# A three-layer interaction network with an MLP: the last tiles of layers 1 and 2 cut to half height and paired on TensorE

## The chip, the cores and the metric

The kernel runs on one NeuronCore of a Trainium2 chip. The metric is the device time of one execution in microseconds (us), lower is better. The time before is 1278.39 us, the median of 3 runs.

## The reference

1024 samples have 39 fields, each an embedding of D = 16 numbers gathered from a table. On these a compressed interaction network of three layers works, and its sums go through a small MLP to one number per sample. Everything is float32.

```
x: [batch, 39, 16]         h = x
for layer i in 0, 1, 2:    Wr = W_i as [39, h.shape[1], 128]
    out = relu(einsum('bfd,bgd,fgs->bsd', x, h, Wr) + b_i)      # 128 maps per sample and d
    layers 0, 1:  h, direct = out[:, :64], out[:, 64:]          # 64 maps go on, 64 are kept
    layer 2:      direct = out
z = sum over d of the concatenated directs                      # 64 + 64 + 128 = 256
y = relu(relu([z, dense] @ W_top1 + b1) @ W_top2 + b2) @ W_top3 # 272 -> 512 -> 256 -> 1
```

So for each column (sample, d) a layer multiplies every field f with every map g of the layer before and takes 128 weighted sums over all pairs (f, g).

## The kernel before

The batch is cut into 32 chunks (`CHUNKS`) of 32 samples, each 16 x 32 = 512 columns (`N`). In each chunk the pairs (f, g) lie on the partitions: a tile is 128 pairs x 512 columns, its products are made elementwise and then multiplied on TensorE by a 128 x 128 weight tile into one PSUM bank (`acc[c % 2]`), where all tiles of a layer add up.

Layer 0 uses the symmetry of x with x and has 7 tiles of 120 rows. Layers 1 and 2 have 20 tiles each of 128 rows: the 64 maps stand twice on the partitions in PSUM (`hb`), once straight (half 0) and once turned by 32 rows (half 1), and `xa` holds four fields, each broadcast to 32 rows (row block q has field 10 q + tile). So tiles 0 to 9 with half 0 and tiles 0 to 9 with half 1 cover 40 fields x 64 maps. Field 39 doesn't exist: its ids point to a row of zeros behind the tables, and its weights are zero.

There are three ways to multiply a tile, set by the kind of its `Op(kind, layer, half, tile0, tiles)` (lines 55 to 74; an op is one to three tiles handled by one instruction per engine):

- "plain": VectorE makes the product `zp` (line 449), TensorE multiplies it in float32 (line 557; the trace shows two multiplies a tile).
- "pool": VectorE makes the product `zs` (line 454), ScalarE casts it to the high part `zh` (line 671), GpSimd subtracts to get the low part `zl` (line 382), and TensorE does three multiplies a tile in fp32r: low weights x high, high x low, high x high (lines 568 to 570).
- "dve": the same with the product `zd` in PSUM (line 459) and the subtraction on VectorE (line 466).

A chunk has 19 plain tiles and 28 split ones. The maps of the next layer are written by ScalarE from `acc` to `hb` (lines 695 to 715, a ring of three banks). The sums over d are two reductions on VectorE (lines 481 and 488).

The order on each engine is written out by hand, one loop body per step `c` (lines 493 to 519 for VectorE, 602 to 628 for TensorE, 761 to 789 for ScalarE, 397 to 408 for GpSimd), and work of chunks c - 1, c, c + 1 and c + 2 is interleaved. On TensorE a step goes: P3(c) of layer 1, layer 0 of c + 1, then layer 2 of c (D5, F4, F5, P4, P5, D4, D6, P6) with the two transposes of gathered rows for c + 2 (line 533), then layer 1 of c + 1 (D1, F1, P1, P2, D2, F2, D3). Rings couple the engines: `zp` has 3 buffers, `zs` 2, `zh`/`zl` 4. From step 8 on a step also holds a piece of the MLP, between layer 0's FC and FA or behind P5 (lines 586 to 597): four pieces for the first MLP layer, two for the second, one for the third. The first matmul of a first-layer piece (L586) has the 16 dense features as its rows, the next two (L587, L588) have 128 rows, all with 224 columns.

SP stores the transposed x to DRAM (`x_rows`) and loads it back in the layouts of layer 0 (`lx`, `ly`) and layers 1 and 2 (`xa`, two buffers), once VectorE has made all products of the layer that read the buffer (`products_done`).

Of the kernel before, what the change touches and what calls it, by code (L numbers as in the profile page):

```python
# [10 lines left out]
ALU = mybir.AluOpType  # L11
# [3 lines left out]
P = 128  # L15
FIELDS = 39
FP = 40
# [26 lines left out]
FIRST = TILES // 2  # L44


class Op:

    def __init__(self, kind, layer, half, tile0, tiles):
# [3 lines left out]
D0 = Op("dve", 0, 0, 0, 2)  # L55
FA = Op("plain", 0, 0, 2, 1)
FB = Op("plain", 0, 0, 3, 3)
FC = Op("plain", 0, 0, 6, 1)
P1 = Op("pool", 1, 0, 0, 3)
D1 = Op("dve", 1, 0, 3, 2)  # L60
P2 = Op("pool", 1, 0, 5, 3)
F1 = Op("plain", 1, 0, 8, 2)
D2 = Op("dve", 1, 1, 0, 2)
P3 = Op("pool", 1, 1, 2, 3)
D3 = Op("dve", 1, 1, 5, 2)
F2 = Op("plain", 1, 1, 7, 3)
F4 = Op("plain", 2, 0, 0, 2)
P4 = Op("pool", 2, 0, 2, 3)
D4 = Op("dve", 2, 0, 5, 2)
D5 = Op("plain", 2, 0, 7, 3)  # L70
P5 = Op("pool", 2, 1, 0, 3)
P6 = Op("pool", 2, 1, 3, 3)
D6 = Op("plain", 2, 1, 6, 2)
F5 = Op("plain", 2, 1, 8, 2)
L0_UV = {D0: (1, 1), FA: (0, 0), FB: (0, 1), FC: (1, 3)}


PRODUCTS = ((D2, 0), (F2, 0), (P3, 0), (D3, 0), (FC, 1), (D0, 1), (FA, 1), (FB, 1), (P4, 0), (F4, 0), (D5, 0),
            (D4, 0), (P5, 0), (F5, 0), (P6, 0), (D6, 0), (D1, 1), (P1, 1), (F1, 1), (P2, 1))
CASTS = ((P1, 0), (P2, 0), (D2, 0), (P3, 0), (D3, 0), (D0, 1), (P4, 0), (P5, 0), (D4, 0), (P6, 0), (D1, 1))  # L80
POOL_LOWS = ((P6, -1), (P1, 0), (P2, 0), (P3, 0), (P4, 0), (P5, 0))
DVE_LOWS = ((D2, 0), (D3, 0), (D0, 1), (D4, 0), (D1, 1))
MATMULS = ((P3, 0), (FC, 1), (FA, 1), (FB, 1), (D0, 1), (D5, 0), (F4, 0), (F5, 0), (P4, 0), (P5, 0), (D4, 0),
           (D6, 0), (P6, 0), (D1, 1), (F1, 1), (P1, 1), (P2, 1), (D2, 1), (F2, 1), (D3, 1))
# [7 lines left out]
SPLITS = [sum(op.tiles for op in ops if op.kind != "plain") for ops in LAYER_OPS]  # L92
# [4 lines left out]
def weight_places(ops):  # L97

    places, split, plain = {}, 0, 0
    for op in ops:  # L100
        if op.kind == "plain":
            places[op], plain = plain, plain + op.tiles
        else:
            places[op], split = split, split + op.tiles
# [24 lines left out]
POOL_NO = numbered(PRODUCTS, ("pool",))  # L129
DVE_NO = numbered(PRODUCTS, ("dve",))  # L130
# [3 lines left out]
USED_NO = numbered(MATMULS, ("plain", "pool", "dve"))  # L134
# [4 lines left out]
PLAIN_RING, POOL_RING, SPLIT_RING, ACC_RING, HB_RING = 3, 2, 4, 2, 3  # L139
# [724 lines left out]
```

## Time and profile before

| | |
|---|---|
| median of 3 runs (lowest, highest) | 1278.39 us (1277.80, 1278.89) |
| profiled execution, its own time | 1278.98 us |
| its span in the trace | 1277.2 us |
| TensorE busy | 1216.6 us, 95%, 4188 matmuls |
| TensorE weight loads busy | 776.4 us, 61% |
| VectorE busy | 1129.9 us, 88%, 869 instructions |
| ScalarE busy | 774.3 us, 61% |
| GpSimd busy | 1009.3 us, 79% |
| mean granted clock of TensorE | 0.995 |

How to read it: PE is TensorE's multiplies, PEld its weight loads, DVE VectorE, ACT ScalarE, POOL GpSimd, SP SyncE. L557 is line 557 of the kernel. Matmuls are pipelined, so the duration of one (0.59 us for a pass of a plain tile) is longer than the distance from its start to the start of the next (0.43 us); the chain of waits shows the latter. "issue" as a releaser means that the engine waited for nothing that the trace shows.

### The profile page before, as it was taken

To read this page: it belongs to the slowest core of one execution; us is meant where nothing else is said; L and a number is where in the kernel's file an instruction comes from. 1 tells how busy PE (TensorE), PEld (TensorE's weight loads), DVE (VectorE), ACT (ScalarE), POOL (GpSimd) and SP (SyncE) were. 2 spreads that over 40 slices of the span, in tenths; PEclk is the share of its full clock that TensorE was granted. 3 is DMA by queue.
4 is the path that set the end of the run, shared out by engine and by line. 5 is a ranking of instruction groups with operands and counts; after the bars stand their busy time and mean duration, and the time that the engine had idled before them with its cause. 6 is when DMAs were issued, how large, how long until landed. Compare 5 with 4: busy or idle time off the path is not lost.

```text
span 1277.2 us, 12917 instructions
## 1 busy us (share of the span) xinstructions
PE 1216.6 (95%) x4188; PEld 776.4 (61%) x4188; DVE 1129.9 (88%) x869; ACT 774.3 (61%) x903; POOL 1009.3 (79%) x519
## 2 busy tenths in 40 slices
PE   0599999999999999999999999999999999999988
PEld 0266666666666666666666666666666666666555
DVE  1599999999999999999999999999999998998963
ACT  1366566676655667665657766566766565675652
POOL 7588888888888888888888888888888888883543
PEclk9899999999999999999999999999999999999998
DMA  6775666655566665556765555666545667554400
GB/s 164 154 152 105 123 136 133 116 102 106 107 119 132 134 119 98 100 105 122 136 134 109 93 109 103 131 136 126 107 95 100 119 133 133 116 105 97 87 0 1
DMA packets 79214, 143.63 MB, mean 112 GB/s; under 512 B 45474, under 2 KB 50842, under 8 KB 74923
## 3 DMA queue, kind: packets, MB, share of 16 engines
q1 hardware_dynamic: 68019, 139.62, 54.5%
q0 software_dynamic: 10240, 2.64, 2.2%
q10 hardware_dynamic: 888, 0.55, 0.3%
q8 instruction: 33, 0.54, 0.2%
q14 instruction: 34, 0.28, 0.1%
HBM read 138.50 MB, written 4.26 MB: 112 GB/s over the span
## 4 chain that ended last, share of the span: by engine, by line
PE 73%; ACT 2%; POOL 1%; issue 1%; DVE 0%; ACTq 0%
PE acc L557 32%; PE acc L568 13%; PE acc L569 13%; PE acc L570 13%; POOL zl L382 1%; ACT hb L674 1%; PE misc L592 1%; PE misc L587 1%; PE misc L586 1%; ACT zh L671 1%; PE misc L588 0%; PE misc L533 0%; PE misc L596 0%; ACT r L674 0%; DVE zp L449 0%
## 5 line engine op out<-in xcount | busy, mean ns | idle before, releaser
L382 POOL TENSOR_TENSOR zl<-zs,zh 128x1536 fp32r<-128x1536 f32 x192 | 670.3, 3499 | 160.6 <-ACT zh L671 159.7
L557 PE MATMUL acc<-zp,wp 128*128 128x512 f32 (+1 forms) x1216 | 565.9, 600 | 29.1 <-DVE zp L449 19.5
L568 PE MATMUL acc<-zh,ws 128*128 128x512 f32 (+1 forms) x896 | 419.2, 468 | 9.6 <-DVE zl L466 7.5
L372 POOL DMA_INDIRECT xg<-in_table,index x320 | 337.4, 1055 | 84.2 <-issue 79.2
L557 PEld LDWEIGHTS acc<-zp,wp 128*128 128x128 f32 (+1 forms) x1216 | 229.3, 192 | 242.8 <-issue 211.6
L569 PE MATMUL acc<-zl,ws 128*128 128x512 f32 (+1 forms) x896 | 354.6, 396 | 0.0
L570 PE MATMUL acc<-zh,ws 128*128 128x512 f32 (+1 forms) x896 | 354.2, 395 | 0.0
L454 DVE TENSOR_TENSOR zs<-xa,hb 128x1536 f32<-128x1536 f32 x192 | 335.9, 1749 | 19.8 <-issue 19.2
L671 ACT CAST zh<-zs 128x1536 fp32r<-128x1536 f32 x192 | 283.0, 1474 | 111.5 <-DVE zs L454 110.8
L674 ACT ACTIVATE hb<-acc,bias 32x512 f32<-32x512 f32 (+1 forms) x384 | 248.5, 647 | 148.4 <-PE acc L570 133.9
L671 ACT CAST zh<-zd 128x1024 fp32r<-128x1024 f32 (+1 forms) x160 | 162.2, 1014 | 198.9 <-DVE zd L459 152.9
L449 DVE TENSOR_TENSOR zp<-xa,hb 128x1024 f32<-128x1024 f32 x192 | 264.7, 1393 | 1.4 <-PE acc L557 1.4
L466 DVE TENSOR_TENSOR zl<-zd,zh 128x1024 fp32r<-128x1024 f32 (+1 forms) x160 | 195.5, 1222 | 59.9 <-ACT zh L671 59.4
L568 PEld LDWEIGHTS acc<-zh,ws 128*128 128x128 f32 (+1 forms) x896 | 168.8, 188 | 83.0 <-issue 45.8
L569 PEld LDWEIGHTS acc<-zl,ws 128*128 128x128 f32 (+1 forms) x896 | 168.9, 188 | 71.1 <-issue 37.8
L570 PEld LDWEIGHTS acc<-zh,ws 128*128 128x128 f32 (+1 forms) x896 | 168.7, 188 | 41.0
L459 DVE TENSOR_TENSOR zd<-xa,hb 128x1024 f32<-128x1024 f32 x128 | 156.8, 1225 | 13.2 <-issue 9.0
L449 DVE TENSOR_TENSOR zp<-lx,ly 120x512 f32<-120x512 f32 (+1 forms) x96 | 123.1, 1310 | 14.8 <-DMA lx<-x_rows 13.0
L674 ACT ACTIVATE r<-acc,bias 64x512 f32<-64x512 f32 (+1 forms) x96 | 65.6, 683 | 13.1 <-PE acc L570 12.0
L488 DVE TENSOR_REDUCE sum<-r 128x32 f32<-128x512 f32 x32 | 33.4, 1044 | 10.5 <-ACT r L674 10.5
L459 DVE TENSOR_TENSOR zd<-lx,ly 120x1024 f32<-120x1024 f32 x32 | 39.1, 1221 | 0.0
L481 DVE TENSOR_REDUCE sum<-r 128x32 f32<-128x512 f32 x32 | 33.0, 1030 | 0.0
(50 smaller groups left out, 147.2 us busy)
## 6 DMA issues: line engine op xcount, KB each, us to landing
xa<-x_rows SPq DMA_DIRECT2D x124, 640.0 KB, 17.4
ly<-x_rows SPq DMA_DIRECT2D x93, 320.0 KB
lx<-x_rows SPq DMA_DIRECT2D x93, 160.0 KB
xg<-in_table,index POOLq DMA_INDIRECT x320, 5.3
x_rows<-xt SPq DMA_DIRECT2D x64, 40.0 KB, 1.7
xa<-x_rows SPq DMA_DIRECT2D x8, 320.0 KB, 7.4
wt<-in_wt SPq DMA_DIRECT2D x2, 512.0 KB, 23.0
xa<-in_w SPq DMA_DIRECT2D x1, 960.0 KB, 6.9
```

The source lines that it names most:

```text
L372: nc.gpsimd.indirect_dma_start(xg[:, c % K, m, :], None, io["table"], bass.IndirectOffsetOnAxis(index[:, c, m:m + 1].bitcast(U32), 0)).the ...
L382: nc.gpsimd.tensor_tensor(zl[:, slot, 0:op.tiles], zs[:, POOL_NO[op, c] % POOL_RING, 0:op.tiles], zh[:, slot, 0:op.tiles].bitcast(F32), AL ...
L449: nc.vector.tensor_tensor(zp[0:rows, n % PLAIN_RING, 0:op.tiles], a, b, ALU.mult).then_inc(plain_ready, 1)
L454: nc.vector.tensor_tensor(zs[0:rows, n % POOL_RING, 0:op.tiles], a, b, ALU.mult).then_inc(split_product, 1)
L459: nc.vector.tensor_tensor(zd[0:rows, 0:op.tiles], a, b, ALU.mult).then_inc(split_product, 1)
L466: nc.vector.tensor_tensor(zl[0:rows, slot, 0:op.tiles], zd[0:rows, 0:op.tiles], zh[0:rows, slot, 0:op.tiles].bitcast(F32), ALU.subtract).t ...
L557: last = nc.tensor.matmul(out, wp[layer][:, at + j, :], zp[0:rows, n % PLAIN_RING, j, :], start=(first and j == 0), stop=(final and j == o ...
L568: nc.tensor.matmul(out, low, zhj, start=(first and j == 0), stop=False)
L569: nc.tensor.matmul(out, high, zlj, start=False, stop=False)
L570: last = nc.tensor.matmul(out, high, zhj, start=False, stop=(final and j == op.tiles - 1))
L671: nc.scalar.copy(zh[0:rows, n % SPLIT_RING, 0:op.tiles], src).then_inc(high_ready, 1)
L674: return nc.scalar.activation(out, src[rows, :], ACT.Relu, bias=bias[rows, col:col + 1])
```

## The change

It does four things.

- All ops are renamed by layer (D0 becomes D0a, F4 F2a, D5 F2b, ...) and the tiles are dealt out to them anew; the kinds, tile counts and places of the ops stay as they were, but for F1 (now F1a) and F5 (now F2c), which have one tile instead of two.
- A new kind "half" has one op in layer 1 (`E1`, tile 9 of half 0) and one in layer 2 (`E2`, tile 9 of half 1). It uses 64 rows. Field 39 becomes a second copy of field 29 (`TWIN`): the ids and table starts of field 29 are gathered for it, and in layers 1 and 2 the weights too. So the full tile 9 of the one half covers both halves of the maps for field 29, and the other tile 9 needs only fields 9 and 19, its lower 64 rows.
- VectorE makes the half product from the lower rows of `xa` and `hb` into `zx`, on its lower rows for layer 1 and on its upper rows for layer 2; TensorE multiplies it, in float32 like a plain tile, with the same rows of `wx`. E2(c) and E1(c + 1) follow each other in TensorE's queue, behind D1a(c + 1).
- The weights `wp1` and `wp2` are one tile smaller each, and `wx` is loaded behind them.

The diff without the renamed lines of GpSimd and ScalarE and without declarations:

```diff
+TWIN, TWIN_OF = 39, 29
-FC = Op("plain", 0, 0, 6, 1)
+F0a = Op("plain", 0, 0, 0, 1)
...
-F1 = Op("plain", 1, 0, 8, 2)
+F1a = Op("plain", 1, 0, 5, 1)
...
-D3 = Op("dve", 1, 1, 5, 2)
+D1c = Op("dve", 1, 1, 8, 2)
+E1 = Op("half", 1, 0, 9, 1)
...
-F5 = Op("plain", 2, 1, 8, 2)
+F2c = Op("plain", 2, 1, 3, 1)
...
+E2 = Op("half", 2, 1, 9, 1)
...
-L0_UV = {D0: (1, 1), FA: (0, 0), FB: (0, 1), FC: (1, 3)}
+L0_UV = {F0a: (1, 1), D0a: (1, 2), F0b: (0, 0), F0c: (0, 1)}
...
+        low_rows, high_rows = slice(0, H), slice(H, S)
+        HALF_ROWS = (None, low_rows, high_rows)
+
+        def half_of(c, op):
+
+            return zx[HALF_ROWS[op.layer], (c + op.layer) % HALF_RING, :]
...
+                    elif op.kind == "half":
+                        sp.wait_ge(half_ready, HALF_NO[op, c] + 1)
...
+            sp.dma_start(wx[:], io["wx"]).then_inc(wx_loaded, 16)
...
+                if op.kind == "half":
+                    if c >= HALF_RING:
+                        dve.wait_ge(used, USED_NO[op, c - HALF_RING] + 1)
+                    nc.vector.tensor_tensor(half_of(c, op), xa[low_rows, c % 2, op.tile0, :],
+                                            hb[HB_NO[op.layer, c, op.half] % HB_RING][low_rows, :], ALU.mult).then_inc(half_ready, 1)
+                    return
...
-                product(c, P5)
-                product(c, F5)
-                product(c, P6)
-                low(c, D4)
-                product(c, D6)
-                product(c + 1, D1)
-                product(c + 1, P1)
-                product(c + 1, F1)
-                low(c + 1, D1)
-                product(c + 1, P2)
+                product(c, P2b)
+                product(c, F2c)
+                product(c, P2c)
+                low(c, D2a)
+                product(c, F2d)
+                product(c, E2)
+                product(c + 1, D1a)
+                product(c + 1, P1a)
+                product(c + 1, E1)
+                product(c + 1, F1a)
+                low(c + 1, D1a)
+                product(c + 1, P1b)
...
+                if op.kind == "half":
+                    if c == 0:
+                        pe.wait_ge(wx_loaded, 16)
+                    pe.wait_ge(half_ready, HALF_NO[op, c] + 1)
+                    last = nc.tensor.matmul(out, wx[HALF_ROWS[layer], :], half_of(c, op), start=first, stop=final)
...
-                matmuls(c, D4)
-                matmuls(c, D6)
-                matmuls(c, P6)
-                matmuls(c + 1, D1)
-                matmuls(c + 1, F1)
-                matmuls(c + 1, P1)
-                matmuls(c + 1, P2)
+                matmuls(c, D2a)
+                matmuls(c, F2d)
+                matmuls(c, P2c)
+                matmuls(c + 1, D1a)
+                matmuls(c, E2)
+                matmuls(c + 1, E1)
+                matmuls(c + 1, F1a)
+                matmuls(c + 1, P1a)
+                matmuls(c + 1, P1b)
...
+                            elif op.kind == "half":
+                                act.wait_ge(half_ready, HALF_NO[op, before] + 1)
...
+    Wp[TWIN] = Wp[TWIN_OF]
...
+        if op.kind == "half":
+            first = rows[:P // 2]
+            half = Wp[TILES * (first // (P // Q)) + op.tile0, (first + P // Q * op.half) % H]
+            continue
...
+    fields = np.r_[0:FIELDS, TWIN_OF]
...
-        "ids": np.pad(a["ids"], ((0, 0), (0, FP - FIELDS))).reshape(CHUNKS, B, E, GATHERS)
+        "ids": a["ids"][:, fields].reshape(CHUNKS, B, E, GATHERS)
...
+        "wx": np.concatenate([half1, half2]),
```

## Rows read from the trace of the kernel before

**Rows 1.** The page: busy us, share of the span, instructions.

```profile
PE 1216.6 (95%) x4188; PEld 776.4 (61%) x4188; DVE 1129.9 (88%) x869; ACT 774.3 (61%) x903; POOL 1009.3 (79%) x519
```

**Rows 2.** Stretches: length, each engine's busy us (count), granted clock, DMA share, GB/s.

```profile
82.47:341.14 258.67, 254.75 (x869) 161.50 (x868) 248.23 (x190) 165.99 (x189) 220.45 (x113) 1.00 0.61 118
341.14:1168.23 827.09, 827.09 (x2867) 530.97 (x2866) 772.52 (x595) 528.01 (x617) 682.71 (x343) 1.00 0.59 115
```

**Rows 3.** Timeline of PE at two transposes: start us, us, instruction.

```profile
119.34 0.38 PE L533 MATMUL misc<-ident,xg 128*80 128x128 f32 x2
...
156.30 0.38 PE L533 MATMUL misc<-ident,xg 128*80 128x128 f32 x2
```

**Rows 4.** Chain of waits, 604 to 645: start us, us on it, what.

```profile
604.67 3.44 PE acc L557 x8
608.10 0.24 PE acc L568
...
608.80 0.23 PE acc L568
...
617.52 0.23 PE acc L568
...
622.74 0.23 PE acc L568
...
633.17 0.57 PE misc L586 x2
633.74 0.58 PE misc L587 x2
634.32 0.38 PE misc L588 x2
```

**Rows 5.** Timeline of PEld, TensorE's weight loads, around an MLP piece.

```profile
631.92 0.42 PEld L557 LDWEIGHTS acc<-zp,wp 120*128 120x128 f32 x2
633.10 0.29 PEld L586 LDWEIGHTS misc<-dense_y,wt1d 16*128 16x128 f32 x2 [0.76 <-issue]
633.67 0.30 PEld L587 LDWEIGHTS misc<-sum,wt 128*128 128x128 f32 x2 [0.28 <-issue]
...
634.97 0.19 PEld L557 LDWEIGHTS acc<-zp,wp 120*128 120x128 f32 x1 [0.24 <-issue]
```

**Rows 6.** Timeline of DVE: start us, duration us, instruction.

```profile
612.77 1.22 DVE L466 TENSOR_TENSOR zl<-zd,zh 128x1024 fp32r<-128x1024 f32 x1
613.90 1.75 DVE L454 TENSOR_TENSOR zs<-xa,hb 128x1536 f32<-128x1536 f32 x1
615.57 1.23 DVE L459 TENSOR_TENSOR zd<-xa,hb 128x1024 f32<-128x1024 f32 x1
...
630.26 0.68 DVE L449 TENSOR_TENSOR zp<-lx,ly 120x512 f32<-120x512 f32 x1
630.85 1.75 DVE L449 TENSOR_TENSOR zp<-lx,ly 120x1536 f32<-120x1536 f32 x1
```

**Rows 7.** Waits, 119 to 157, one period: us in total, times, longest us.

```profile
DVE zl L466 <- ACT zh L671: 1.3, 2, 1.1
...
PEld acc L557 <- ACT hb L674: 1.0, 1, 1.0
```

**Rows 8.** Waits, 641.94 to 679.59, one later period.

```profile
DVE zl L466 <- ACT zh L671: 1.8, 2, 1.6
```

**Rows 9.** Writers of zp on VectorE: count, duration ns least/median/most, first and last start.

```profile
L449 DVE TENSOR_TENSOR zp<-xa,hb x192: 1201/1216/1759, 54.1 to 1253.5; 128x1024 f32<-128x1024 f32 x128, 128x1536 f32<-128x1536 f32 x64
L449 DVE TENSOR_TENSOR zp<-lx,ly x96: 680/1454/1984, 35.9 to 1197.4; 120x512 f32<-120x512 f32 x64, 120x1536 f32<-120x1536 f32 x32
```

**Rows 10.** Timeline of POOL: start us, duration us, instruction.

```profile
618.15 3.49 POOL L382 TENSOR_TENSOR zl<-zs,zh 128x1536 fp32r<-128x1536 f32 x1
```

**Rows 11.** The page, DMA issues: count, KB each, us from issue to landing.

```profile
xa<-x_rows SPq DMA_DIRECT2D x124, 640.0 KB, 17.4
xg<-in_table,index POOLq DMA_INDIRECT x320, 5.3
```

More of the change, by code:

```diff
@@ L81 @@
[L81 to L84, printed above, removed]
+F0a = Op("plain", 0, 0, 0, 1)
+D0a = Op("dve", 0, 0, 1, 2)
+F0b = Op("plain", 0, 0, 3, 1)
+F0c = Op("plain", 0, 0, 4, 3)
+D1a = Op("dve", 1, 0, 0, 2)
+P1a = Op("pool", 1, 0, 2, 3)
@@ new lines @@
+F1a = Op("plain", 1, 0, 5, 1)
+P1b = Op("pool", 1, 0, 6, 3)
+D1b = Op("dve", 1, 1, 0, 2)
+F1b = Op("plain", 1, 1, 2, 3)
+P1c = Op("pool", 1, 1, 5, 3)
+D1c = Op("dve", 1, 1, 8, 2)
+E1 = Op("half", 1, 0, 9, 1)
+P2a = Op("pool", 2, 0, 0, 3)
+F2a = Op("plain", 2, 0, 3, 2)
+F2b = Op("plain", 2, 0, 5, 3)
+D2a = Op("dve", 2, 0, 8, 2)
+P2b = Op("pool", 2, 1, 0, 3)
+F2c = Op("plain", 2, 1, 3, 1)
+P2c = Op("pool", 2, 1, 4, 3)
+F2d = Op("plain", 2, 1, 7, 2)
+E2 = Op("half", 2, 1, 9, 1)
+L0_UV = {F0a: (1, 1), D0a: (1, 2), F0b: (0, 0), F0c: (0, 1)}
@@ new lines @@
+PRODUCTS = ((D1b, 0), (F1b, 0), (P1c, 0), (D1c, 0), (F0a, 1), (D0a, 1), (F0b, 1), (F0c, 1), (P2a, 0), (F2a, 0),
+            (F2b, 0), (D2a, 0), (P2b, 0), (F2c, 0), (P2c, 0), (F2d, 0), (E2, 0), (D1a, 1), (P1a, 1), (E1, 1),
+            (F1a, 1), (P1b, 1))
+CASTS = ((P1a, 0), (P1b, 0), (D1b, 0), (P1c, 0), (D1c, 0), (D0a, 1), (P2a, 0), (P2b, 0), (D2a, 0), (P2c, 0),
+         (D1a, 1))
+POOL_LOWS = ((P2c, -1), (P1a, 0), (P1b, 0), (P1c, 0), (P2a, 0), (P2b, 0))
+DVE_LOWS = ((D1b, 0), (D1c, 0), (D0a, 1), (D2a, 0), (D1a, 1))
@@ L86 @@
+MATMULS = ((P1c, 0), (F0a, 1), (F0b, 1), (F0c, 1), (D0a, 1), (F2b, 0), (F2a, 0), (F2c, 0), (P2a, 0), (P2b, 0),
+           (D2a, 0), (F2d, 0), (P2c, 0), (D1a, 1), (E2, 0), (E1, 1), (F1a, 1), (P1a, 1), (P1b, 1), (D1b, 1),
+           (F1b, 1), (D1c, 1))
 MAPS = ((2, 0, 0), (2, 1, 0), (1, 1, 1), (1, 0, 1))
@@ L91 @@
 LAYER_OPS = [[op for op, _ in PRODUCTS if op.layer == layer] for layer in range(3)]
-SPLITS = [sum(op.tiles for op in ops if op.kind != "plain") for ops in LAYER_OPS]
+SPLITS = [sum(op.tiles for op in ops if op.kind in ("pool", "dve")) for ops in LAYER_OPS]
 PLAINS = [sum(op.tiles for op in ops if op.kind == "plain") for ops in LAYER_OPS]
@@ L102, in weight_places @@
             places[op], plain = plain, plain + op.tiles
-        else:
+        elif op.kind != "half":
             places[op], split = split, split + op.tiles
@@ L129 @@
 POOL_NO = numbered(PRODUCTS, ("pool",))
+HALF_NO = numbered(PRODUCTS, ("half",))
 DVE_NO = numbered(PRODUCTS, ("dve",))
@@ L133 @@
 DVE_LOW_NO = numbered(DVE_LOWS, ("dve",))
-USED_NO = numbered(MATMULS, ("plain", "pool", "dve"))
+USED_NO = numbered(MATMULS, ("plain", "pool", "dve", "half"))
 PLAIN_OP = {n: key for key, n in PLAIN_NO.items()}
@@ L822, in tile_rows12 @@
             tiles[:, at] = Wp[TILES * (rows // (P // Q)) + op.tile0 + j, (rows + P // Q * op.half) % H]
-    return tiles
+    return tiles, half
 def kernel(**inputs):
```

128 lines of the change are left out of this document (57 added, 71 removed).

## The prediction

> **What bounds the kernel now.** I read the page's first part, then the stretches, the chain of waits, the timelines of single engines and last the waits. TensorE is busy 95% of the span and VectorE 88% [rows 1], so both are candidates, and the stretches have to decide. Each step of the steady loop issues one pair of transposes; between two pairs lies one chunk's work, a period [rows 3]. The first stretch of [rows 2] holds 7 such periods: 258.67 / 7 = 36.95 us each. The next holds 22: 827.09 / 22 = 37.60 us each. The top MLP runs beside the chunks only in the second.
>
> Work of TensorE in a period without MLP, from [rows 4]: a plain tile is two multiplies of 3.44 / 8 = 0.43 us (two passes), a split tile is three multiplies that take 608.80 - 608.10 = 0.70 us. 19 plain tiles are 38 x 0.429 = 16.3, 28 split tiles 19.6, the transposes 0.2: 36.1 us. In the early stretch the period is 0.85 us longer, and the trace has one wait of TensorE for it, for ScalarE's maps [rows 7]. That is not TensorE's own limit: those maps wait in ScalarE's queue behind a cast of VectorE's product. VectorE waits only 1.3 us a period, for casts of its own products that follow these at a fixed distance [rows 7]. So early periods are bound by VectorE (with that fixed gap), the 22 later ones by TensorE: its busy time equals the stretch, 827.09 of 827.09 [rows 2], and VectorE waits 1.8 us for casts, 0.5 more [rows 8]. There 1.5 us of MLP come on top of 36.1.
>
> **The price of a tile of few rows, which the change pays.** The MLP piece has it. Six passes over 224 columns should cost the same each; L588, 128 rows, takes 0.38 for two [rows 4]. L586, with 16 rows, takes 0.57 and L587, the first full one behind it, 0.58. So going from full height to few rows costs 0.19 to 0.20 us and going back 0.20. [Rows 5] says why: between plain tiles the load unit idles 0.24 us and loads beside the multiply before it, but ahead of L586 it idles 0.76, which is that multiply's whole 0.43 and 0.09 more. So the pipe empties, and then the load itself lies bare: two loads of 0.18 to 0.19 take 0.29 together, so the second starts 0.11 behind the first. L587 shows the same on the way back. The trace has it for 16 rows, not for 64. I take 0.20 each way for 64, the nearest row; the bounds are 0, if 64 rows pass for full height, and 0.20.
>
> The Trainium skill (TensorEngine Tiling (Array Packing), Key Properties) says that changing the tiling mode drains the engine and speaks against the change in the same way; the rows of L586 and L587 agree, with 0.39 us for both ways.
>
> **The change, part by part.**
>
> (a) TensorE. Per chunk two plain tiles of 128 rows go: 4 passes, 4 x 0.429 = 1.715 us. Two half tiles come, next to each other in the queue: E2(c) on the upper rows (passes a, b), then E1(c+1) on the lower ones (passes c, d). They write different banks. A pass of 64 rows streams the same 512 columns, so it is 0.43 long (L586's 16 rows take 0.187 per 224 columns as the full L588 does). No row shows two multiplies in one array at a time. If starts keep the order of the queue, b can't start before a has left its rows, c can't start before b, and d must wait for c on its own rows. Side by side are then only b and c: three lengths, not two. 3 x 0.429 + 2 x 0.20 = 1.69, that is 0.03 us less than before. The load of c may start during a (its rows are idle) or, as every load in [rows 5] between full tiles, only when the multiply before it has started; then 0.11 us of it lie bare and the pair costs 1.80, 0.08 more. The rows don't decide between them, since there the reserve of the rows is always occupied. I take the middle, +0.025 us a pair.
>
> The Trainium skill (TensorE: Matmul & The Clock Gate, Part 3: Packing small matmuls) has multiplies in strict order of start and end, loads for other rows pulled ahead, and starts about 4 ns apart. No row here shows it; by it the pair would be at the lower end, -0.03.
>
> 24 pairs lie where TensorE decides (22 periods and two more behind the last transposes): 24 x 0.025 = +0.6 us, bounds 24 x -0.03 = -0.7 and 24 x 0.08 = +1.9. E2 of the last chunk stands alone: same two passes as a full tile and two switches, +0.4. The lone E1 of chunk 0 is in the start, which waits elsewhere.
>
> (b) VectorE. F1 and F5 lose a tile each and two products of one tile come: same columns, two more instructions. From start to start [rows 6]: 3 tiles 1.67, 2 tiles 1.13, 1 tile 0.59 to 0.60; two ones instead of a two cost 1.195 - 1.13 = 0.065. Twice: +0.13 us a period. Bounds: 0, since columns don't shrink, and 0.26, double, since the one-tile row is of 120 rows out of SBUF and E2's product writes the other half of the rows. I take 0.13. In the 7 early periods, and in the one before them, it is paid in full: 8 x 0.13 = +1.0. In the later ones it goes into VectorE's waiting, which was 0.5 us longer. A one-tile product can take far more: those with both inputs in SBUF (lx, ly) reach 1.98 us, against 0.68 for one tile at its least. But the ones that read a map from PSUM, as the new ones do, stay between 1.20 and 1.76 for two and three tiles [rows 9], so I leave that out.
>
> (c) Waits that move. TensorE now waits for E2's and E1's products. D1a comes first: its low part is done at 612.77 + 1.22 = 613.99 and multiplied at 617.52 [rows 4, 6]; TensorE arrives 0.86 earlier (F5 lost a tile) and the low part is 0.13 later, which leaves 2.5 us. The half products are made before it or 1.2 us ahead of its end. P2's low part ends at 618.15 + 3.49 = 621.64 and is multiplied at 622.74 [rows 4, 10]: 1.1 us, of which 0.13 goes. Behind these waits stands only TensorE's own queue. SP waits for E2's product where it waited for D6's, 0.6 us later, and only then loads xa for two chunks on, which lands in 17.4 us [rows 11] and is first read by D1a about a period later: 0.6 us of some 17 to spare. E2 is the last reader of its map bank, whose next writer stands in ScalarE's queue behind casts of products that VectorE makes after E2. A slot of zx was last used two chunks ago.
>
> (d) Loads and gathers. wp1 and wp2 lose 64 KB each, wx adds 64 KB and one issue by SP, which then idles until the first transposes at 19 us: nothing. Field 39's 32 rows in every tenth gather come from table 29 instead of one zero row; gathers run three chunks ahead and land in 5.3 us [rows 11]: nothing.
>
> **Sum.** 1278.98 (the profiled execution: its span of 1277.2 and 1.8 around it) + 0.6 + 0.4 + 1.0 = 1281.0. With the bounds of (a) it is 1279.7 to 1282.3, with those of (b) as well 1278.7 to 1283.3. The median of the runs shown, 1278.39, lies 0.6 below the profiled one: 1280.4, own range 1278.1 to 1282.7.
>
> **Rivals.**
>
> A. Both halves run fully beside each other: a with c, b with d, as if each half had its own queue. For it: the halves share neither rows nor bank; against it: b stands between a and c in the one queue. Pair: 2 x 0.429 + 0.40 = 1.26, -0.457. The same holds for the forecast's overlap without drains (3 x 0.429, -0.43). The 22 periods fall from 37.60 to 37.14, just above VectorE's 36.95 + 0.13 = 37.08, and the shortest are held there: -9.5 instead of -10.05; two late pairs -0.9; +0.4 and +1.0 as before: -9.0, so 1269.4. The Trainium skill's rule that tiles run loads and multiplies independently (TensorEngine Tiling (Array Packing), Key Properties) would bring this about; no row here shows it.
>
> B. Nothing runs side by side in this two-pass arithmetic, but the drains are paid: 4 passes + 0.40, +0.40 a pair. It decides on TensorE from the first period that TensorE binds: 24 x 0.40 = +9.6, +0.4, +1.0: +11.0, so 1289.4, slower. For it: no row shows overlap, and the drains are measured. Against it: the two half tiles differ in rows and bank, so nothing named in the rows makes them exclude each other.
>
> C. The change doesn't do what it says: 64 rows are treated like 120, no drain and no overlap. TensorE as before, VectorE +1.0: 1279.4.
>
> **Chances.** The forecast 0.43 (b beside c), A 0.27, B 0.18, C 0.07, anything else 0.05. What a measurement of this kernel can tell from no change is 0.2%, 2.6 us: within it lie 1275.8 to 1281.0. Of the forecast's share a little over half falls in (the load is pulled ahead), the rest is slower; C falls in, A is faster, B slower. Faster 0.29, same 0.31, slower 0.40. The range takes in A, C and the forecast and leaves B's centre out: 1268.5 to 1286.
>
> **What would show it.** In TensorE's timeline the starts of the four half passes: a about 0.2 us late, c 0 to 0.11 behind b, d 0.43 behind c, and the next full tile's load 0.1 after d has run out. c beside a means A; c 0.43 behind b means B; no late load at the edges means C. The 7 early periods should be 37.08 whatever the pair does, the 22 later ones 37.57 to 37.68 (A: 37.1, B: 38.0). The new products should stand 0.6 us apart from their next. A wait of TensorE for D1a, E1 or P1b, or for VectorE in the later periods, would show (c) wrong.

## The result, and the profile after

The changed kernel takes 1269.53 us (median of 4 runs, 1267.56 to 1270.21), beside 1278.29 for the kernel before in the same session. The ratio is 0.9929, with a 95% interval of 0.9912 to 0.9946: faster by 0.7%, some 8.8 us. The forecast was 1280.4, no change or slightly slower. The result lies at the number of rival A (1269.4). The profiled execution took 1269.78, with a span of 1268.0 and a granted clock of 0.996.

The first part of the page of the changed kernel, to be read beside [rows 1]:

```profile
PE 1204.8 (95%) x4188; PEld 757.6 (60%) x4188; DVE 1130.2 (89%) x933; ACT 777.7 (61%) x903; POOL 1011.0 (80%) x519
```

Shares hardly moved; only TensorE did less. The stretches say where. These are the four stretches of the changed kernel, cut at the same transposes as [rows 2] (length, then busy us and count of PE, PEld, DVE, ACT and POOL, granted clock, DMA share, GB/s):

```profile
48.69:83.99 35.30, 26.34 (x80) 15.26 (x79) 27.72 (x23) 20.16 (x25) 24.86 (x14) 0.90 0.86 141
83.99:342.81 258.82, 253.33 (x869) 157.14 (x868) 245.44 (x204) 166.84 (x189) 220.31 (x113) 1.00 0.63 119
342.81:1161.59 818.78, 818.00 (x2867) 518.70 (x2866) 775.13 (x640) 530.39 (x617) 684.24 (x343) 1.00 0.60 116
1161.59:1268.00 106.41, 96.70 (x358) 62.17 (x356) 71.31 (x59) 54.09 (x68) 48.77 (x14) 0.98 0.20 40
```

| stretch | before | after | difference |
|---|---|---|---|
| start | 82.47 | 83.99 | +1.5 |
| 7 early periods | 258.67 | 258.82 | +0.15 |
| 22 later periods | 827.09 | 818.78 | -8.3 |
| tail | 108.97 | 106.41 | -2.6 |
| span | 1277.2 | 1268.0 | -9.2 |

So the gain lies in the later periods, where TensorE decides, and in the tail. A typical later period fell from 37.65 to 37.20 us, that is by 0.45; the first of them takes 37.56 and one takes 38.04, so that the 22 together gain 8.3 and not 22 x 0.45 = 9.9. The counts show the other half of the change: VectorE has 640 instructions in the later stretch where it had 595, two a period more, for 2.6 us of busy time in all. In the early periods TensorE had 3.9 us in which it stood idle; now it has 5.5, and the length is the same.

The timeline of TensorE's multiplies in the changed kernel at one pair, a window over the whole of it (start, duration from first start to last end, instruction, count):

```profile
430.95 0.39 PE L605 MATMUL acc<-zh,ws 128*128 128x512 f32 x1
431.27 1.13 PE L586 MATMUL acc<-zx,wx 64*128 64x512 f32 x4
432.33 1.13 PE L592 MATMUL acc<-zp,wp 128*128 128x512 f32 x2
```

Four half passes stand in 1.13 us. The same pair, with the window cut so that it catches the first starts and then the later ones:

```profile
431.27 0.70 PE L586 MATMUL acc<-zx,wx 64*128 64x512 f32 x2
...
431.80 0.60 PE L586 MATMUL acc<-zx,wx 64*128 64x512 f32 x2
```

The first line holds a and c, the second b and d. The starts of a and c lie 0.007 us apart (431.268 and 431.275), those of b and d as well. In the queue b stands between a and c. The lines don't say which half a pass belongs to; that a doesn't run beside b is shown by apart, below, where a half tile on its own takes both of its lengths. A pass of the lower rows thus starts ahead of one of the upper rows that was issued before it. Whether the two passes of one multiply stand in the queue singly, these lines can't tell; four_times shows the same across whole multiplies.

The weight loads of the changed kernel at the same place, to be read beside [rows 5] (in brackets the idle time ahead of a load):

```profile
431.27 0.30 PEld L586 LDWEIGHTS acc<-zx,wx 64*128 64x128 f32 x4 [0.36 <-issue]
432.33 0.30 PEld L592 LDWEIGHTS acc<-zp,wp 128*128 128x128 f32 x2 [0.76 <-DVE zp L477]
432.86 0.19 PEld L603 LDWEIGHTS acc<-zh,ws 128*128 128x128 f32 x1 [0.24 <-issue]
```

Four loads in 0.30 us, the time that two of full height take at an edge; so they too go two by two. On either side the load unit waits longer than the usual 0.24 us or less, and the first load lies bare. These are the two drains, and L586 of [rows 5] (0.76) shows the same for 16 rows. From the end of the last full multiply to the point from which the next full one streams is 1.25 us: two lengths of 0.429 and two drains of 0.20.

VectorE's timeline of the changed kernel around the two half products (start, duration, instruction), beside [rows 6]:

```profile
607.59 0.68 DVE L469 TENSOR_TENSOR zx<-xa,hb 64x512 f32<-64x512 f32 x1
608.19 1.21 DVE L487 TENSOR_TENSOR zd<-xa,hb 128x1024 f32<-128x1024 f32 x1
...
611.11 0.67 DVE L469 TENSOR_TENSOR zx<-xa,hb 64x512 f32<-64x512 f32 x1
611.71 0.67 DVE L477 TENSOR_TENSOR zp<-xa,hb 128x512 f32<-128x512 f32 x1
```

Each is 0.60 us ahead of the next product, the price that the forecast gave it.

### The profile page after: what moved, and what is told of

It reads as the page before. It is cut to its first block, busy times and chain, and to the rows that moved or that the text cites. A ratio compares the mean times of both kernels' runs of the same rounds, so it can differ in the third digit from the quotient of the medians.

```text
span 1268.0 us, 13139 instructions
## 1 busy us (share of the span) xinstructions
PE 1204.8 (95%) x4188; PEld 757.6 (60%) x4188; DVE 1130.2 (89%) x933; ACT 777.7 (61%) x903; POOL 1011.0 (80%) x519
## 4 chain that ended last, share of the span: by engine, by line
PE 82%; POOL 3%; ACT 3%; DVE 3%; issue 2%; ACTq 0%; DVEq 0%
PE acc L592 31%; PE acc L603 15%; PE acc L604 15%; PE acc L605 15%; POOL zl L404 3%; PE acc L586 3%; ACT zh L708 2%; DVE zs L482 1%; ACT hb L711 1%; DVE zp L477 1%; PE misc L627 1%; PE misc L622 1%; PE misc L621 1%; PE misc L623 0%; ACT r L711 0%
## 5 line engine op out<-in xcount | busy, mean ns | idle before, releaser
L592 PE MATMUL acc<-zp,wp 128*128 128x512 f32 (+1 forms) x1088 | 513.0, 602 | 31.6 <-DVE zp L477 20.6
L592 PEld LDWEIGHTS acc<-zp,wp 128*128 128x128 f32 (+1 forms) x1088 | 201.4, 191 | 236.0 <-issue 190.5
L477 DVE TENSOR_TENSOR zp<-xa,hb 128x512 f32<-128x512 f32 (+1 forms) x192 | 229.6, 1210 | 0.2 <-PE acc L592 0.2
L477 DVE TENSOR_TENSOR zp<-lx,ly 120x512 f32<-120x512 f32 (+1 forms) x96 | 111.5, 1190 | 20.2 <-DMA lx<-x_rows 13.2
L469 DVE TENSOR_TENSOR zx<-xa,hb 64x512 f32<-64x512 f32 x64 | 43.3, 676 | 1.0
L516 DVE TENSOR_REDUCE sum<-r 128x32 f32<-128x512 f32 x32 | 33.8, 1057 | 10.0 <-ACT r L711 10.0
```

The source lines that it names most:

```text
L477: nc.vector.tensor_tensor(zp[0:rows, n % PLAIN_RING, 0:op.tiles], a, b, ALU.mult).then_inc(plain_ready, 1)
L592: last = nc.tensor.matmul(out, wp[layer][:, at + j, :], zp[0:rows, n % PLAIN_RING, j, :], start=(first and j == 0), stop=(final and j == o ...
```

## The experiments

Theory 1, after the result: starts keep the queue's order only on rows that they share. The two halves run beside each other over their whole length (1.25 us a pair), and the two drains are the only price. Theory 2, its rival: something else brought the gain (the order of the lists, the fewer tiles of F1 and F5, the other buffers), and the pair is as dear as forecast. The time of a later period is quoted below as the typical one, since single periods carry a late load.

**same_half.** Both half tiles on the upper rows, so that nothing can run side by side, all else kept.

```diff
-        HALF_ROWS = (None, low_rows, high_rows)
+        HALF_ROWS = (None, high_rows, high_rows)
```

(`wx` and `zx` get a second place for it, and the weights are laid out to fit.)

> Both half tiles on the upper 64 rows (E1 too), still next to each other, with the same drains and the same VectorE work; result unchanged. Theory (each half of the array takes its own multiplies in order, so a starts with c and b with d): with one half in use the four passes stand in a row, 4 x 0.43 + 0.40 = 2.11 us instead of 1.25, +0.86 a pair. Late periods 37.20 + 0.86 = 38.06 us, 24 pairs: 1269.5 + 20.6 = 1290 us (1287 to 1294, the early periods may take some of it). Rival 1 (a pass of 64 rows is itself cheaper, and the common start in the trace is only how it is modelled): no change, 1269.5. Rival 2 (the second tile's first pass rides beside the first tile's second pass whatever rows they use, since they write different banks): +0.43 a pair at most, 1280.

Measured: 1289.99 us (1289.6 to 1291.5), ratio 1.0094 (1.0077 to 1.0111): slower than before. A later period takes 38.03, 0.83 more than in the changed kernel, for two lengths of 0.86 that no longer overlap. The chain of waits at a pair, first of same_half, then of the changed kernel (start, us on it, what):

```profile
435.98 1.91 PE acc L586 x4
437.89 1.05 PE acc L592 x2
```

```profile
431.34 1.06 PE acc L586 x4
432.40 1.06 PE acc L592 x2
```

The second line of each holds two full passes, 0.86, and 0.20 of the drain back to full height; the first line holds the drain into the halves and four lengths in the one kernel (0.20 + 1.72), two in the other (0.20 + 0.86). Rival B's number (1289.4) is this kernel's.

**full_rows.** The same two tiles at full height, with weights of zero in the lower 64 rows: no drain, and no overlap.

```diff
-        HALF_ROWS = (None, low_rows, high_rows)
+        HALF_ROWS = (None, slice(0, P), slice(0, P))
```

> E1 and E2 with all 128 rows (the other 64 meet zero weights), in the same places; result unchanged. This is all of the change but the narrow rows: no drain, no overlap, the two added VectorE products kept. Theory: 4 x 0.43 = 1.72 instead of 1.25 a pair, so late periods at 37.66 us, and 1269.5 + 24 x 0.46 = 1280.6 us minus the lone E2's 0.4: 1280 (1278.5 to 1282), the kernel before plus what the two products cost; the trace shows no late load at the pair. Rival (the gain came from the new order of products and multiplies, not from the pair): near 1269.5.

Measured: 1278.03 (10 runs, 1277.39 to 1279.34), ratio 0.9999 (0.9989 to 1.0008). The stretches of full_rows:

```profile
80.98:341.34 260.36, 256.41 (x869) 161.09 (x868) 247.29 (x204) 166.04 (x189) 221.06 (x114) 1.00 0.60 117
341.34:1168.51 827.17, 827.08 (x2867) 531.23 (x2866) 775.79 (x640) 530.35 (x617) 683.09 (x343) 1.00 0.59 115
```

827.17 for the 22 later periods, beside 827.09 before [rows 2]: the rest of the change, with its new order and two more products, is worth nothing there. Theory 2 falls. In the early periods the rest does cost something: a typical one takes 37.22, 0.27 more than before, and the trace has a stall of TensorE of 0.36 us ahead of P2a that the kernel before doesn't have (shift, below, is about it). The pair's gain covers that in the changed kernel. The chain has 1.72 us for the four passes, so the whole gain of a later period is 1.72 - 1.25 = 0.47, by the trace 0.44 (37.64 to 37.20). The total lies 2 us under what was expected, although the early stretch lost 1.7: against the kernel before, the start is 1.5 us and the tail 1.9 us shorter.

**apart.** F1a is put between the two half tiles.

```diff
                 matmuls(c, E2)
-                matmuls(c + 1, E1)
                 matmuls(c + 1, F1a)
+                matmuls(c + 1, E1)
```

> F1a's full tile between E2 and E1. Theory: each half tile alone costs 2 x 0.43 + 0.40 = 1.26, together 2.52 instead of 1.25: +1.27 a pair, late periods 38.47 us, 1269.5 + 24 x 1.27 = 1300 us (1297 to 1304). Rival (drains are paid once per stretch of queue, or only on the way in): +0.86 to +1.06, 1290 to 1295.

Measured: 1301.73, one run; a later period 38.42, which is 1.22 more than in the changed kernel: two lengths (0.86) and two more drains (0.4). Its chain of waits:

```profile
438.40 1.05 PE acc L586 x2
439.46 1.06 PE acc L592 x2
440.51 1.05 PE acc L586 x2
441.56 0.43 PE acc L603
```

Each group of two passes costs 1.05 where 0.86 is its streaming. Each change of height takes 0.20, for 64 rows as for 16, going in and coming out.

**four_times, three_times and alternate.** How far does the overlap reach? If each half had a queue of its own, eight passes of the one and eight of the other would take eight lengths. If a multiply can only be brought forward past a few others, the second half starts late. In four_times each half tile is multiplied four times in a row, three of them with weights of zero (all of it below with TIMES = 4; three_times has TIMES = 3, two of them with zeros).

```diff
-                    last = nc.tensor.matmul(out, wx[HALF_ROWS[layer], :], half_of(c, op), start=first, stop=final)
+                    for k in range(TIMES):
+                        last = nc.tensor.matmul(out, wx[HALF_ROWS[layer], min(k, 1), :], half_of(c, op),
+                                                start=(first and k == 0), stop=(final and k == TIMES - 1))
```

> Each half tile is multiplied four times in a row (three times with zero weights, so the result is unchanged): eight passes for the upper half, then eight for the lower. Tells how far ahead the lower half may start. Theory A (each half has a queue deep enough for all eight): both halves run fully beside each other, +6 passes x 0.43 = +2.57 us a pair, late periods 39.8, early ones 38.2 to 39.5, in all 1335 to 1345 us; the first lower pass starts with the first upper one. Theory B (the lower half may only pass a few queued multiplies, as two here): the first lower pass starts late by the rest, so 8 + (8 - k) passes for a look-ahead of k: for k = 2, 14 passes, +12 x 0.43 = +5.1 us a pair, late periods 42.3, in all about 1410 us.

Measured: 1404.21, a later period 41.56: 4.36 more than in the changed kernel, 10.2 lengths. The pair takes 12 lengths, neither 8 nor 14. The load unit's timeline of four_times at a pair:

```profile
428.07 0.29 PEld L588 LDWEIGHTS acc<-zx,wx 64*128 64x128 f32 x2 [0.36 <-issue]
428.61 0.19 PEld L588 LDWEIGHTS acc<-zx,wx 64*128 64x128 f32 x1 [0.24 <-issue]
429.04 0.19 PEld L588 LDWEIGHTS acc<-zx,wx 64*128 64x128 f32 x1 [0.24 <-issue]
429.47 0.19 PEld L588 LDWEIGHTS acc<-zx,wx 64*128 64x128 f32 x1 [0.24 <-issue]
429.90 1.16 PEld L588 LDWEIGHTS acc<-zx,wx 64*128 64x128 f32 x7 [0.24 <-issue]
431.30 0.19 PEld L588 LDWEIGHTS acc<-zx,wx 64*128 64x128 f32 x1 [0.24 <-issue]
```

Five loads come one a length; then seven stand in 1.16 us, two a length and more. So the lower half begins beside the fifth of the eight upper passes, and 4 + 8 = 12 lengths result. So the first lower pass starts while three upper ones, a whole multiply of the program among them, are still to start. That fits a reach of four passes: a pass can start beside the one that stands four passes before it in the queue. Four passes are two float32 multiplies of the program, and no run tells which of the two is counted. It was a reading after the fact, so two kernels put it to the test. three_times has six passes a half (2 + 6 = 8 lengths); alternate has the passes of four_times, but issues E2 and E1 in turn, so that the next of the other half is always within reach (8 lengths for 16 passes):

```diff
-                matmuls(c, E2)
-                matmuls(c + 1, E1)
+                halves(c)
...
+                for t in range(TIMES):
+                    for k, op in todo:
+                        last = nc.tensor.matmul(acc[k % ACC_RING][:], wx[HALF_ROWS[op.layer], min(t, 1), :], half_of(k, op),
+                                                start=False, stop=(op is E2 and t == TIMES - 1))
```

> Each half tile three times in a row (six passes each; twice with zero weights). In four_times the lower half began when the upper one's fifth pass of eight did, with three more queued behind it: 4 + 8 = 12 lengths. Theory (a look-ahead counted in multiplies: a lower pass may start once at most four upper ones, the running one included, are left ahead of it): the lower half begins with the third upper pass, 2 + 6 = 8 lengths, 6 more than in the changed kernel: late periods 37.20 + 6 x 0.43 + 0.1 = 39.9, about 1336 us. Rival (it begins at the middle of the upper ones): with the fourth pass, 3 + 6 = 9 lengths, late periods 40.3, about 1347 us.

> Each half tile four times, upper and lower in turn in the queue. Theory (look-ahead of four multiplies): the other half is always within reach, so all eight passes of each half run side by side, 8 lengths instead of the 12 of four_times: late periods 37.20 + 6 x 0.43 = 39.8, about 1335 us, and the starts of the two halves stay within 0.01 us of each other. Rival (a turn costs something of its own, an exposed load of 0.11 us or a start in queue order): 0.11 to 0.43 us more at each of the seven turns, late periods 40.5 to 42.8.

Measured: three_times has later periods of 39.86 us (2.66 / 0.429 = 6.2 lengths more, 8.2 in all), alternate 39.74 (7.9 in all). Both are what a reach of four gives. The totals are 18 and 13 us over what was expected (three_times 1354.15, alternate 1347.82). Both expectations come to some 25 longer pairs, but the seven early periods grew as well, by 17.1 us together in three_times and 16.4 in alternate. Of three_times, at a granted clock of 0.991, the start is 3.9 us and the tail some 6 us longer than in the changed kernel; that part isn't explained. Its multiplies at a pair, in the timeline:

```profile
454.02 3.70 PE L617 MATMUL acc<-zx,wx 64*128 64x512 f32 x16
```

**no_pair, no_products, no_pair_gather, no_pair_sum, before_sum.** Why did the early periods gain nothing and lose nothing? In no_pair TensorE leaves the two half tiles out; VectorE still makes their products.

```diff
-                matmuls(c, E2)
-                matmuls(c + 1, E1)
```

> TensorE leaves both half tiles out (their share of the sums is missing); VectorE still makes their products. Tells what bounds the early periods and how far the next bound is. Theory A (VectorE, with its fixed waits, needs 36.95 us a period, as I forecast for the early stretch): all periods at 36.9 to 37.1, early ones unchanged, late ones 37.20 to 37.0, in all 1262 to 1266 us. Theory B (the early periods too are TensorE's work plus its stalls, 1.1 to 1.3 us): early 36.97 - 1.25 = 35.7, late 37.20 - 1.25 = 35.95, in all about 1232 us. Same_half, full_rows and apart speak for B above 37 us: there early periods move with the late ones, always 0.42 below them.

Measured: 1260.91. All periods, early and late, now take 36.94 us. The later stretch of no_pair:

```profile
340.33:1153.26 812.93, 797.11 (x2780) 511.25 (x2779) 775.35 (x640) 530.06 (x617) 683.69 (x343) 1.00 0.59 117
```

TensorE is idle for 16 of these 813 us. There is a floor at 36.94, and the early periods of the kernels before and after (36.95 and 36.97) stand on it. My forecast took it for VectorE's. no_products tests that: VectorE leaves out both products as well, 1.2 us a period.

```diff
-                product(c, E2)
-                product(c + 1, E1)
```

> As no_pair, and VectorE leaves the two half products out too. If VectorE sets the period of no_pair, every period here is 2 x 0.60 = 1.2 us shorter than there; if ScalarE, GpSimd or the x loads set it, the periods stay, and VectorE waits longer. If TensorE sets it, they stay as well.

Measured: 1262.16, periods of 36.94 again. VectorE's busy time fell by 11.7 us in the later stretch, less than half of the 22 x 1.2 us taken out, and the stretch's length did not fall:

```profile
341.53:1154.77 813.24, 797.28 (x2779) 511.20 (x2778) 763.65 (x596) 530.19 (x617) 683.70 (x343) 1.00 0.59 117
```

Next suspect: GpSimd's queue, in which a gather stands ahead of a low part. In no_pair_gather one of the gathers goes ahead of P1a's.

```diff
                 low(c - 1, P2c)
+                if c >= 0:
+                    gather(c + 3, range(0, 1))
                 low(c, P1a)
```

> No_pair (both half tiles left out on TensorE), and GpSimd's ten gathers for c + 3 dealt out anew: the first goes ahead of P1a's subtraction, where GpSimd idles 1.73 us, and the long row behind P1c's has seven instead of eight. Theory (the 36.94 us that neither TensorE's 1.25 us nor VectorE's 1.2 us moved are GpSimd's: subtractions, gathers and that gap, in a loop with the two zs buffers): one gather of 1.2 to 1.3 us leaves the loop, periods 35.6 to 35.8 early, 35.9 to 36.3 late where TensorE then binds; about 1225 to 1235 us. Rival 1 (ScalarE's or the x loads' path sets 36.94): unchanged, 1261. Rival 2 (VectorE is close behind with its casts' waits): 36.2 to 36.8, 1240 to 1256.

Measured: 1261.42, periods of 36.94. That doesn't clear GpSimd's queue: the edit shortened the row of gathers behind P1c's low part, and one gather still stands between the low parts of P1b and P1c, as before. The chain of waits of no_pair shows what is left (start, us on it, what):

```profile
190.68 1.68 DVE zs L480
192.36 0.65 DVE zp L475
...
193.89 0.84 ACT zh L704
...
196.50 1.40 ACT zh L704
...
199.93 1.02 ACT zh L704
...
200.97 0.68 ACT r L707
...
201.68 1.49 ACT zh L704
...
203.23 7.00 POOL zl L404 x2
...
210.27 0.50 PE acc L601
```

The chain goes from VectorE through a row of ScalarE's casts and maps, without a gap worth the name, to two low parts of GpSimd and then to TensorE.

What starts VectorE's part stands in no line of waits. Its first product for layer 0 in a period (`zp<-lx,ly`, one tile, both inputs in SBUF) takes 0.68 us at its least [rows 9], but when it starts while a low part runs on GpSimd, it isn't over until 0.56 us behind the end of that. The same place in a later period (start, duration), first in no_pair, then in no_products:

```profile
654.64 3.51 POOL L404 TENSOR_TENSOR zl<-zs,zh 128x1536 fp32r<-128x1536 f32 x1
657.43 1.28 DVE L475 TENSOR_TENSOR zp<-lx,ly 120x512 f32<-120x512 f32 x1
```

```profile
655.89 3.50 POOL L404 TENSOR_TENSOR zl<-zs,zh 128x1536 fp32r<-128x1536 f32 x1
657.98 1.97 DVE L475 TENSOR_TENSOR zp<-lx,ly 120x512 f32<-120x512 f32 x1
```

The low part ends at 658.15 and the product at 658.71 in the one, at 659.39 and 659.95 in the other. So this product took back 0.69 of the 1.2 us that no_products freed; the run shows that the two half products don't set the floor, not that VectorE has no part in it. With this step the loop closes without TensorE. In no_pair it goes from 166.31 to 203.23: on GpSimd the low parts of P1a, P1b and P1c with a gather ahead of the last (to 177.90), on VectorE the held product (to 178.46) and the instructions behind it without a wait (to 192.42), on ScalarE the row above (to 203.17). That is the 36.92 us of the period. It is read from the traces; no kernel took the held product or that gather out.

One piece of ScalarE's row can go elsewhere: the `r` map (0.68) of `summed0`, which stands ahead of P1a's cast.

```diff
-                summed0(c)
                 high(c, P1a)
+                summed0(c)
```

> No_pair with ScalarE's row of layer 0's sums (summed0, 0.68 us) behind the cast of P1a instead of ahead of it. Theory (a loop VectorE, ScalarE's row, GpSimd, TensorE and back sets 36.94): 0.68 us leave it, all periods near 36.26, 1259.1 - 31 x 0.68 = 1238 to 1242 us. Rival (VectorE with its waits, or the loads of x): unchanged at 36.94, 1261.

Measured: 1255.75; early periods 36.79, late 36.76. The floor moved, so ScalarE's row is part of what held it, but it moved by 0.15 and not by 0.68: something else holds the period 0.15 further down, and what it is wasn't tested. The later stretch of no_pair_sum, where TensorE is still idle for 12 us:

```profile
339.14:1149.21 810.07, 797.75 (x2779) 512.04 (x2778) 770.84 (x640) 529.87 (x617) 685.46 (x343) 1.00 0.61 118
```

The same edit alone in the kernel before, where the cast is P1's:

```diff
-                summed0(c)
                 high(c, P1)
+                summed0(c)
```

> The kernel before with the same one edit. Theory: its early periods (36.95) are held by the same loop; they fall, to TensorE's 36.1 plus what is left of its stall, 36.3 to 36.6; the late ones, bound by TensorE, stay at 37.65: 1278.4 - 8 x 0.5 = 1274 us. Rival (VectorE, as forecast): early periods stay at 36.95.

Measured: 1276.06, one run. Its early periods fell from 36.95 to 36.88, all seven alike (36.86 to 36.89) but far less than the 36.3 to 36.6 expected; its later ones stayed at 37.65. The floor moves a little, the bound of TensorE doesn't.

**shift, tall_wide, all_together, tall_wide_sum.** What can still be had? In the early periods of the changed kernel TensorE has a new stall of 0.36 us ahead of P2a, for GpSimd's low part, since F2c, which is multiplied ahead of it, lost a tile. shift takes the lost tile from F2d instead.

```diff
-F2c = Op("plain", 2, 1, 3, 1)
-P2c = Op("pool", 2, 1, 4, 3)
-F2d = Op("plain", 2, 1, 7, 2)
+F2c = Op("plain", 2, 1, 3, 2)
+P2c = Op("pool", 2, 1, 5, 3)
+F2d = Op("plain", 2, 1, 8, 1)
```

> The tile that layer 2 lost is taken from F2d (behind P2a and P2b in TensorE's queue) and not from F2c (ahead of them); otherwise the changed kernel. In its early periods TensorE has a second stall of 0.36 us ahead of P2a, waiting for GpSimd's low part, which the kernel before did not have: with F2c one tile shorter it comes there 0.86 us earlier. Theory: that stall goes, early periods fall by up to 0.36 to 36.6 to 36.95 us (down to whatever bounds no_pair), the late ones stay at 37.20: 1267 to 1269.5 us. Rival (VectorE bounds them, and F2c's longer product ahead of P2c delays GpSimd): no change or 0.1 a period slower, 1269.5 to 1271.

Measured: 1268.82 (1268.04 to 1270.67), ratio 0.9926 (0.991 to 0.9943), not to be told from the changed kernel. The stall ahead of P2a shrinks, the periods stay at 36.94 early and 37.21 late: filling a stall in a period that something else holds brings nothing.

tall_wide uses the drains' price where the kernel pays it unasked, in the MLP: the 16-row multiply is padded to 128 rows of zeros, the one-column last layer to 128 columns.

```diff
-        wt1d = sb("wt1d", [DENSE, M1])
-        wt3 = sb("wt3", [P, T2])
+        wt1d = sb("wt1d", [P, M1])
+        wt3 = sb("wt3", [P, T2 * P])
...
-                        last = nc.tensor.matmul(out[0:1, :], wt3[:, s:s + 1], h2[:, s, 0:width],
+                        last = nc.tensor.matmul(out, wt3[:, s * P:(s + 1) * P], h2[:, s, 0:width],
```

> The changed kernel, with the narrow multiplies of the MLP made full: the 16 dense rows padded to 128 rows of zeros, and the one-column last layer to 128 columns. Theory: each of the 20 first-layer pieces saves two drains, 0.39 us, each of the 5 last pieces 0.29. Late periods with such a piece fall from 37.20 to 36.81 (or to the bound of no_pair), those with a second-layer piece stay at 37.19: 12 to 15 x 0.25 to 0.39 = 3 to 6 us, and up to 2 us in the tail: 1262 to 1266 us. Rival (the drain stands beside a wait for sums or banks that ends no earlier): 1269 to 1270.

Measured: 1261.78 (1261.2 to 1263.3), ratio 0.9871 (0.9855 to 0.9888). Its later stretch, 4.2 us shorter than that of the changed kernel, with the same count of multiplies:

```profile
340.65:1155.23 814.58, 814.27 (x2867) 522.41 (x2866) 774.74 (x639) 529.98 (x617) 683.87 (x343) 1.00 0.61 117
```

Periods with a piece of the first MLP layer now stand on the floor (36.9), those of the second at 37.3. The rest of the gain is in the tail (2.2 us) and in the start (1.8 us), where the changed kernel has a late load; that last part isn't the padding's.

all_together joins the diffs of tall_wide, shift and no_pair_gather's moved gather, with the pair kept.

> The changed kernel with three edits: the MLP's narrow multiplies made full (tall_wide), the lost tile taken from F2d (shift), and the gather moved ahead of P1a. Theory: with GpSimd's loop shorter TensorE binds everywhere: late periods 36.76 to 36.85, early ones 36.0 to 36.6 (TensorE's 35.6 and its one stall for ScalarE's maps): 1261.8 - 22 x 0.2 - 7 x 0.5 = 1254 us (1250 to 1259). Rival (VectorE or the x loads bind at 36.9): no better than tall_wide, 1261 to 1262.

Measured: 1266.02 (1263.32 to 1269.66), ratio 0.9902 (0.9884 to 0.9921): 12 us over what was expected, and by the medians slower than tall_wide alone, though the two intervals just meet. Its early periods are at 36.97, and single ones are long behind a late load (38.39 one of them).

tall_wide_sum is tall_wide with `summed0(c)` behind `high(c, P1a)`.

> The changed kernel with the MLP's narrow multiplies made full and the sums moved. Theory: the floor drops to 36.26, TensorE binds: late periods with a first-layer piece 36.81, early ones 36.3 to 36.8; against tall_wide 8 x 0.4 + 15 x 0.13 = 5 us less, 1257 us (1255 to 1260). Rival: as tall_wide, 1261 to 1262.

Measured: 1259.79 (1257.86 to 1261.88), ratio 0.9851 (0.9834 to 0.9868). It is faster than the kernels before and after by more than the intervals, and the fastest that computes the whole result; from tall_wide its interval can't be told apart. The floor of 36.26 that was expected isn't there: its typical early period is 36.82, two others take 38.63 and 37.36, and its 22 later periods take 814.55, as in tall_wide.

Not tried: to split F1a into halves too, so that both halves write into one bank of PSUM at a time.

## Why the prediction was wrong

**The step that failed: "c can't start before b".** The forecast said that if starts keep the order of the queue, only b and c run side by side, and put the pair at 1.69 us (1.80 with a bare load). It is 1.25. c starts 7 ns after a, with b between them as issued; same_half, with both tiles on the same rows, takes 1.91 for the part that takes 1.06 here, and full_rows shows that nothing else of the change shortens a later period. Over 24 pairs the error is 24 x (0.025 + 0.457) = 11.6 us. The forecast and the result differ by 10.9.

Part of that step came from reading the timeline of full tiles as if it told the rule for all: in [rows 5] loads and multiplies go strictly one after the other, but there each takes all the rows, so order and occupation can't be told apart. Rival A had the mechanism, the price (-0.457 a pair, measured -0.45) and the sign to look for (c beside a). It got 0.27 where the forecast got 0.43. That its total came out within 0.2 us of the measured one is in part luck: it had the later periods at -9.5 (measured -8.3), the tail at -0.5 (-2.6), start and early periods at +1.0 (+1.65).

The Trainium skill has two rules here, and the runs part them. TensorE: Matmul & The Clock Gate (Part 3: Packing small matmuls) has multiplies start and end in the queue's order. In four_times the first pass of the lower half runs beside the fifth of eight passes of the upper one, with three of them, issued before it, still to start; that is not the queue's order, and the measurement decides. TensorEngine Tiling (Array Packing), Key Properties, has tiles of the array load and multiply independently and a change of mode drain the engine; both halves of it are in the 1.25 us, within the reach of four passes that four_times, three_times and alternate show.

**The drains: right.** 0.20 us each way for 64 rows, the value taken from the 16-row L586 and the full L587 of [rows 4]. The loads' idle times of 0.36 and 0.76 and apart's 1.05 for two passes bear it out.

**VectorE: price right, bound wrong.** The products stand 0.60 us apart, as said, but the +1.0 us in eight periods isn't there: seven early periods cost 0.15 together. They are not bound by VectorE alone. no_products took two products a period from it and the period stayed; no_pair_sum moved the floor from ScalarE's row. The forecast saw two pieces of the evidence, the maps that wait behind a cast in ScalarE's queue [rows 7] and the one-tile products of `lx` and `ly` that take up to 1.98 us [rows 9], left the second out, and named the engine with the highest busy share (248.23 of 258.67 [rows 2]) as the bound. By the traces it is a loop through GpSimd, VectorE and ScalarE, closed by a product of VectorE that ends only behind GpSimd's low part; the two half products stand outside it.

**The moved waits: right but for one.** D1a, E1, P1b and TensorE's waits for them don't show. The waits of the changed kernel from 157.7 to 194.7, one early period, to be read beside [rows 7]:

```profile
DVE zl L494 <- ACT zh L708: 1.4, 2, 1.1
...
PEld acc L592 <- ACT hb L711: 1.1, 1, 1.1
...
DVE zp L477 <- DMA ly<-x_rows: 0.5, 1, 0.5
PEld acc L603 <- POOL zl L404: 0.5, 1, 0.5
```

The last line is the one missed: ahead of P2a (the low part of GpSimd) TensorE arrives earlier, since F2c lost a tile. The forecast looked at D1a's and P1b's slack and not at P2a's. In full_rows it shows in the early periods (1.7 us for the seven). In the changed kernel it costs nothing, as shift shows, since the floor holds the period anyway.

**Loads and gathers: nothing on the mean, but single ones late.** The waits of the changed kernel from 46 to 86, in the start:

```profile
DVE zp L477 <- DMA ly<-x_rows: 2.6, 1, 2.6
```

One `ly` load is late by 2.6 us, which makes the start 1.5 us longer. Another, by 2.4 us between 1049 and 1087, makes the one later period of 38.04. The kernels of the experiments have such periods too, at other places (38.39 in all_together, 38.63 in tall_wide_sum). Why a load is late is open.

**The sum.** In place of the 22 later periods' +0.55 (22 x 0.025) stands -8.3; in place of the tail's +0.45, -2.6, of which two pairs (-0.9) and the drains of the last E2 (+0.4) explain -0.5; the other 2 us of the tail were not followed up. Start and early periods were put at +1.0 and came to +1.65, by a late load and not by the products.

## What to carry to other kernels

Two tiles of half height on different rows and different banks cost, side by side, one tile and two drains: worth it when they stand next to each other in the queue, within four passes, and are long or many enough to pay the 0.40 us; alone or apart they lose. Pad a narrow multiply between full ones to full height if it is short. Before an engine is called the bound of a period, take some of its work out, and look whether another of its instructions takes the time back: a loop over several engines holds a period at a length that no engine's busy share shows, and one of its links can be an instruction that merely lasts longer.

## What the runs showed of the hardware

- Multiplies of different row halves pass each other: starts 0.007 us apart with another pass issued between them. A reach of four passes fits all the runs: 16 passes took 12 lengths as eight and eight, 8 lengths in turn, and 12 passes took 8 as six and six.
- A change between full and fewer rows costs 0.20 us each way, for 64 rows as for 16 (apart, [rows 4]), hidden by nothing in TensorE's own queue; a pass of 64 rows takes as long as one of 128 (0.43), and padding the MLP's narrow multiplies in rows and columns took 4.2 us from the later periods (818.78 to 814.58).
- A floor under a period, 36.94 us, on which five kernels with different work for TensorE and VectorE (before and after in their early periods, no_pair, no_products, no_pair_gather) came to rest within 0.03 us.
- A one-tile product of VectorE with both inputs in SBUF, started while GpSimd subtracts, ends 0.55 to 0.56 us behind that subtraction: so in 31 chunks of no_pair and 30 of no_products, whether it lasted 0.9 us or 2.0.
